# Second graph convolution: rows to DRAM bank by bank, gathered rows handed to the matmuls in five groups

## The chip, the cores and the metric

The kernel runs on one core of one Trainium2 chip. The metric is the device time of one execution in microseconds (us). Everything below that is read from a trace comes from one profiled execution of the kernel before the change.

## What is computed

Four graph layers run one after the other on 3125 nodes of 128 features and 103125 edges, each behind a layer norm and with a residual. The change touches the third layer alone, two graph convolutions with a small network behind them:

```python
def gcn_conv(feat, src, dst, W, b):
    n = feat.shape[0]
    norm_src = _deg_norm(src, n)
    norm_dst = _deg_norm(dst, n)
    h = feat * norm_src[:, None]
    if W.shape[0] > W.shape[1]:
        h = h @ W
        agg = jax.ops.segment_sum(h[src], dst, num_segments=n)
    else:
        agg = jax.ops.segment_sum(h[src], dst, num_segments=n)
        agg = agg @ W
    return jax.nn.relu(agg * norm_dst[:, None] + b)
h = gcn_conv(feat, src, dst, W1, b1)      # W1: 128 x 256
h = gcn_conv(h, src, dst, W2, b2)         # W2: 256 x 128
z = jax.nn.elu(h @ fc1_w + fc1_b)
return z @ fc2_w + fc2_b
```

The first convolution sums over edges and then multiplies by W1; the second multiplies by W2 and then sums over edges.

## The kernel before

The 3125 nodes are padded to 3200, that is NB = 25 blocks of 128 nodes. The sum over edges is a dense product: an earlier stage has counted the edges between every pair of nodes in a 3200 x 3200 table in DRAM (`c.counts`), and `sums` (lines 2043 to 2050) multiplies, for each of the 25 source blocks, the block's rows (stationary, 128 x 128) with 128 rows of the table (moving, 1600 KB). The products of all blocks accumulate in seven PSUM banks (BANKS = 7, four node blocks a bank, one in the last). `sums` runs twice: `sums(0, work)` for the first convolution, `sums(1, work)` for the second, each of 25 x 7 matmuls in f32, which the trace records as 14 entries a block.

The rows of the table come through a ring of four buffers (`edges`, RING_OF = 4, loop at line 2019): SP issues the load for step n as soon as step n - 4 has been multiplied (semaphore `edges_used`). So four loads stand ready in front of each pass, and after that one load is issued for each block that PE finishes.

Between the two passes lies a chain. DVE moves the sums out of PSUM (`move_sums`, line 2119), PE multiplies with W1 (line 2061), ACT applies bias and relu (line 2093), PE multiplies with W2, bank by bank (line 2067, `second_made` after each bank), and DVE scales each bank into `res` (line 2134, `second_kept` after each bank). The rows of `res` are in natural node order, while the rows of the count table are in another order (by rank), so the rows have to be permuted. This is done through DRAM: ACT waits for all seven banks, then writes the whole of `res` to `c.table_h` in one DMA of 1600 KB (lines 2095 to 2097); POOL waits for that DMA (line 2038) and gathers the rows back into `work` with 25 indirect DMAs, one for each block of 128 rows (`gather_rows`, line 708; the DMA is issued in line 711); PE waits until all 25 have landed (line 2071: `second_in` at `z.stored` = 16 x 25) and begins the second pass.

Behind the second pass DVE moves the sums out again, PE multiplies with fc1, DVE and ACT form the elu, PE multiplies with fc2 and DVE adds the result to `x`. The fourth layer begins behind a barrier of all engines. Before `sums(1, work)`, PE also waits for `second_kept` (line 2070), because the pass writes the PSUM banks that DVE has to have read.

Semaphores of a layer are taken from a pool (`top.sem`) and cleared together at the layer's end (`Semaphores.__exit__`, line 595, between two barriers).

Of the kernel before, what the change touches and what calls it, by code (L numbers as in the profile page):

```python
# [5 lines left out]
P = 128  # L6
# [575 lines left out]
class Semaphores:  # L582
# [8 lines left out]
    def sem(self, name):  # L591
        self.held.append(self.nc.alloc_semaphore(name=name))
        return self.held[-1]
# [107 lines left out]
def scatter_rows(pool, z, perm, table, rows, sem, blocks=None):  # L701

    for b in blocks or range(z.blocks):
        pool.indirect_dma_start(table[:, :], bass.IndirectOffsetOnAxis(ap=perm[:, b, 0:1], axis=0),  # L704
                                rows[:, b, :], None).then_inc(sem, 16)


def gather_rows(pool, z, perm, table, rows, sem):

    for b in range(z.blocks):  # L710
        pool.indirect_dma_start(rows[:, b, :], None, table[:, :],
                                bass.IndirectOffsetOnAxis(ap=perm[:, b, 0:1], axis=0)).then_inc(sem, 16)
# [1249 lines left out]
def graph_convolution(nc, top, z, c, a, x, h, res, work):  # L1962
# [3 lines left out]
    NB = z.blocks  # L1966
    WHOLE = NB * P
    WIDE = 2 * D
    RING_OF = 4
    BANKS = -(-NB // 4)  # L1970
    with ExitStack() as ctx:
        def sb(name, shape, dt=F32):
            return ctx.enter_context(nc.sbuf_tensor(name, shape, dt))

        sem = top.sem
# [15 lines left out]
        sum_moved = sem("l2_sum_moved")  # L1991
        hidden_made, hidden_ready = sem("l2_hidden_made"), sem("l2_hidden_ready")
        second_made, second_kept = sem("l2_second_made"), sem("l2_second_kept")
        second_out, second_in = sem("l2_second_out"), sem("l2_second_in")
        order = sem("l2_order")
        fc1_made, low_ready, exp_ready, fc1_ready = (sem("l2_fc1_made"), sem("l2_low_ready"), sem("l2_exp_ready"),
                                                     sem("l2_fc1_ready"))
# [7 lines left out]
        def columns_of(t):  # L2005
            return slice(512 * t, min(512 * (t + 1), WHOLE))

        def width_of(t):
            return min(512, WHOLE - 512 * t)

        with nc.Block() as block:

            @block.sync
            def _(sp):
                for to, of in loads:
                    sp.dma_start(to, of).then_inc(weights_in, 16)
                for to, of in columns:
                    sp.dma_start(to, of, allow_slow_non_contiguous=True).then_inc(weights_in, 16)
                for n in range(2 * NB):
                    if n >= RING_OF:  # L2020
                        sp.wait_ge(edges_used, n - RING_OF + 1)
                    j = n % NB
                    sp.dma_start(edges[n % RING_OF][:, :], c.counts[j * P:(j + 1) * P, :]).then_inc(edges_in[n % RING_OF], 16)
                    if n == RING_OF:
                        sp.wait_ge(norms_ready, 3)
                        sp.dma_start(c.order_dram.rearrange("(b p) c -> p (b c)", p=P), norm[:, 2, :],
                                     allow_slow_non_contiguous=True).then_inc(norm_out, 16)
                        sp.wait_ge(norm_out, 16)
                        sp.dma_start(norm_row[:, :], c.order_dram.rearrange("n a -> a n")
                                     .to_broadcast([P, WHOLE])).then_inc(norm_in, 16)  # L2030
                    if n == 2 * RING_OF:
                        sp.wait_ge(x_out, z.stored)
                        sp.dma_start(x[:, :, :], c.table[0:z.rows, :].rearrange("(b p) d -> p b d", p=P)).then_inc(x_in, 16)

            @block.gpsimd
            def _(pool):
                scatter_rows(pool, z, c.perms[0], c.table, x, x_out)
                pool.wait_ge(second_out, 16)
                gather_rows(pool, z, c.perms[0], c.table_h, work, second_in)

            @block.tensor
            def _(pe):
                def sums(part, rows):
                    for j in range(NB):
                        n = part * NB + j
                        pe.wait_ge(edges_in[n % RING_OF], 16 * (n // RING_OF + 1))
                        for t in range(BANKS):
                            mm = pe.matmul(ps[:, t, 0:width_of(t)], rows[:, j, :], edges[n % RING_OF][:, columns_of(t)],
                                           start=(j == 0), stop=(j == NB - 1))
                        mm.then_inc(edges_used, 1)  # L2050

                pe.wait_ge(scaled_ready, 1)
                sums(0, work)
                pe.wait_ge(weights_in, arrived)
                pe.wait_ge(sum_moved, 1)
                for t in range(BANKS):
                    for k in range(2):
                        n = 2 * t + k
                        if n >= 8:
                            pe.wait_ge(hidden_ready, n - 7)  # L2060
                        pe.matmul(ps[:, n % 8, 0:width_of(t)], w1[:, k * P:(k + 1) * P], sumT[:, columns_of(t)],
                                  start=True, stop=True).then_inc(hidden_made, 1)
                pe.wait_ge(hidden_ready, 2 * BANKS)
                for t in range(BANKS):
                    for i in range(4 * t, min(4 * t + 4, NB)):
                        for k in range(2):
                            mm = pe.matmul(ps[:, t, (i % 4) * P:(i % 4 + 1) * P], hiddenT[:, k, i * P:(i + 1) * P],
                                           w2[:, k, :], start=(k == 0), stop=(k == 1))
                    mm.then_inc(second_made, 1)
                pe.wait_ge(second_kept, BANKS)  # L2070
                pe.wait_ge(second_in, z.stored)
                sums(1, work)
                pe.wait_ge(sum_moved, 2)
                for t in range(BANKS):
                    pe.matmul(ps[:, t, 0:width_of(t)], fc1[:, :], sumT[:, columns_of(t)],
                              start=True, stop=True).then_inc(fc1_made, 1)
                pe.wait_ge(fc1_ready, 1)
                for t in range(BANKS):
                    for i in range(4 * t, min(4 * t + 4, NB)):
                        mm = pe.matmul(ps[:, t, (i % 4) * P:(i % 4 + 1) * P], hiddenT[:, 1, i * P:(i + 1) * P],  # L2080
                                       fc2[:, :], start=True, stop=True)
                    mm.then_inc(fc2_made, 1)

            @block.scalar
            def _(act):
                act.wait_ge(norms_ready, 1)
                nc.scalar.activation(root[:, :, :], norm[:, :, :], ACT.Sqrt).then_inc(roots_ready, 1)
                act.wait_ge(weights_in, arrived)
                for t in range(BANKS):
                    for k in range(2):  # L2090
                        n = 2 * t + k
                        act.wait_ge(hidden_made, n + 1)
                        nc.scalar.activation(hiddenT[:, k, columns_of(t)], ps[:, n % 8, 0:width_of(t)], ACT.Relu,
                                             bias=b1[:, k:k + 1]).then_inc(hidden_ready, 1)
                act.wait_ge(second_kept, BANKS)
                act.dma_start(c.table_h[0:z.rows, :].rearrange("(b p) d -> p b d", p=P),
                              res[:, :, :]).then_inc(second_out, 16)
                act.wait_ge(low_ready, 1)
                nc.scalar.activation(hiddenT[:, 0, :], hiddenT[:, 0, :], ACT.Exp).then_inc(exp_ready, 1)

# [372 lines left out]
def program(nc, z, a, out):  # L2473
    with ExitStack() as ctx:
# [86 lines left out]
        with Semaphores(nc) as top:  # L2561
            normalize(nc, top, z, "n2", x, h, work, col)
            graph_convolution(nc, top, z, c, a, x, h, res, work)
# [56 lines left out]
```

## Time and profile before

| | us |
|---|---|
| median of three runs | 10129.99 |
| lowest and highest run | 10129.26 and 10130.12 |
| span of the profiled execution, first to last instruction | 10099.9 |
| median less span: what lies around the instructions | 30.1 |
| second pass over the count table (PE, line 2048), start to end | 8387.59 to 8523.77 |
| PE without work ahead of that pass | 40.4 |

The profile's times count from the first instruction, so 8387.59 is a place in the span. An entry of a timeline gives start, duration, engine, line of the kernel, operation, written tile <- read tiles, the count of instructions that the entry merges, and in brackets how long the engine had been idle and what released it. PE is the matmul, PEld the weight load beside it. "SPq" and "ACTq" are DMA issues on the queues of SP and ACT; what such an entry lasts is the issue, not the transfer. "To landing" is the time from the issue to the last byte's arrival. The page counts over the whole span; what matters here lies in some 400 us of it, so nearly all that follows is read from views that are cut to this stretch.

### The profile page before, as it was taken

The numbers are of one execution on the slowest core, as the hardware profiler recorded it, in microseconds if no ns is written. First come the engines' busy times: TensorE is split into PE (matmuls) and PEld (weight loads), VectorE is DVE, ScalarE is ACT, GpSimd is POOL, SyncE is SP. The second block draws the span as 40 slices with busy tenths as digits, with TensorE's granted clock in tenths as the row PEclk, the third lists the DMA queues.
The fourth block names the chain that finished last, engine by engine and source line by source line (L and its number), as shares of the span: only waits on it lengthen the run. The fifth ranks groups of instructions, "written<-read, shape, count | busy, mean of one in ns | idle before, by whom it ended". The sixth has DMA issues, their size and how long they took to land. (4 is left out here: it accounts for less than half of the span.)

```text
span 10099.9 us, 223997 instructions
## 1 busy us (share of the span) xinstructions
PE 6763.0 (67%) x64938; PEld 5493.7 (54%) x64939; DVE 7713.8 (76%) x22268; ACT 5829.3 (58%) x12483; POOL 6595.4 (65%) x5762
## 2 busy tenths in 40 slices
PE   3893986466665666656666588777878876466665
PEld 2892985355554555545555355555555533466664
DVE  9779776577776777767777799899989921677776
ACT  4224226466664666656666499889979910355553
POOL 0777762277776777767777488768768811666665
PEclk8555556678777787778878799999999988777777
DMA  0110116432222322223222322112112264222222
GB/s 24 55 45 13 56 46 213 155 52 53 53 53 45 51 53 53 53 44 52 52 52 53 48 56 57 53 48 59 53 47 56 56 216 160 47 46 47 46 46 43
DMA packets 423322, 633.77 MB, mean 63 GB/s; under 512 B 275623, under 2 KB 332417, under 8 KB 399513
## 3 DMA queue, kind: packets, MB, share of 16 engines
q0 software_dynamic: 192912, 386.73, 18.4%
q1 hardware_dynamic: 162912, 160.51, 5.1%
q10 hardware_dynamic: 67401, 85.32, 2.4%
q8 instruction: 50, 0.82, 0.0%
q14 instruction: 47, 0.39, 0.0%
HBM read 529.07 MB, written 104.66 MB: 63 GB/s over the span
## 5 line engine op out<-in xcount | busy, mean ns | idle before, releaser
L895 POOL DMA_INDIRECT l_land<-table,l_words x3744 | 3602.9, 962 | 1338.2 <-issue 1168.0
L1724 POOL DMA_INDIRECT ell<-gat_stage_pay,gat_stage_at x816 | 1696.5, 2079 | 261.9 <-issue 248.4
L1405 PE MATMUL left_product_ps<-k_w,messageT 128*128 128x128 f32 x5616 | 1047.5, 344 | 526.8 <-ACT messageT L1440 526.8
L1405 PEld LDWEIGHTS left_product_ps<-k_w,messageT 128*128 128x128 f32 x5616 | 884.1, 240 | 735.1 <-ACT messageT L1440 735.1
L2271 PE MATMUL rel_ps<-relation_parts,hot 128*128 128x128 bf16 x11328 | 836.1, 249 | 423.0 <-DVE hot L2370 423.0
L1399 PE MATMUL left_turned_ps<-ident,message 128*128 128x128 f32 x2808 | 564.7, 336 | 742.1 <-DVE message L1531 741.7
L1819 ACT COPY gat_probT<-gat_ps 128x512 f32<-128x512 f32 (+1 forms) x2100 | 1016.0, 552 | 74.6 <-PE gat_ps L1764 65.6
L2271 PEld LDWEIGHTS rel_ps<-relation_parts,hot 128*128 128x128 bf16 x11328 | 815.7, 115 | 444.2 <-DVE hot L2370 444.2
L244 POOL DMA_INDIRECT ell<-pay,position x816 | 841.7, 1031 | 290.7 <-issue 281.4
L1456 ACT ACTIVATE weighed<-kept,l_prob 128x128 f32 x2784 | 889.1, 391 | 59.1 <-ACT l_prob L961 58.9
L1399 PEld LDWEIGHTS left_turned_ps<-ident,message 128*128 128x128 f32 x2808 | 390.6, 174 | 842.5 <-DVE message L1531 839.0
L1452 ACT ACTIVATE right<-left_product_ps 128x512 f32<-128x512 f32 x702 | 417.7, 595 | 649.7 <-DVE l_score L1592 380.7
L295 PE MATMUL looked_ps<-count,loT_wide 128*128 (+1 forms) x3264 | 755.6, 384 | 48.9 <-issue 45.5
L295 PEld LDWEIGHTS looked_ps<-count,loT_wide 128*128 128x128 f32 x3264 | 744.6, 333 | 57.7 <-issue 54.9
L1391 PE MATMUL rel_ps<-relation_parts,hotT 128*128 128x256 bf16 x4248 | 773.0, 334 | 2.0 <-ACT hotT L1435 2.0
L1764 PE MATMUL gat_ps<-ident,gat_logit 128*128 128x128 f32 x3750 | 578.7, 286 | 269.8 <-ACT gat_logit L1811 248.3
L1764 PE MATMUL gat_ps<-ident,work 128*128 128x128 f32 x3750 | 573.6, 284 | 207.7 <-ACT work L1811 179.3
L1770 PE MATMUL gat_ps<-gat_probT,h 128*32 128x128 f32 x15000 | 704.4, 281 | 1.5 <-ACT gat_probT L1819 1.1
L981 DVE TENSOR_REDUCE part<-weighed 128x128 f32<-128x1024 f32 x348 | 667.5, 1918 | 27.1
L353 ACT CAST loT_wide<-loT 128x512 f32<-128x512 bf16 x408 | 251.9, 618 | 701.5 <-PE looked_ps L299 677.1
L1764 PEld LDWEIGHTS gat_ps<-ident,gat_logit 128*128 128x128 f32 x3750 | 408.1, 142 | 435.3 <-ACT gat_logit L1811 289.2
L1592 DVE CUSTOM_DVE_ANT_0 product<-right,left_now 128x128 f32<-128x128 f32 x2784 | 623.8, 287 | 8.6
(333 smaller groups left out, 15791.1 us busy)
## 6 DMA issues: line engine op xcount, KB each, us to landing
gcn_edges<-counts SPq DMA_DIRECT2D x50, 1600.0 KB, 7.9
l_land<-table,l_words POOLq DMA_INDIRECT x3744
rows<-low_dram SPq DMA_DIRECT2D x34, 1536.0 KB
counts<-pair_turned_sb ACTq DMA_DIRECT2D x12, 3200.0 KB, 9.8
logs<-pair_logs ACTq DMA_DIRECT2D x12, 3200.0 KB, 18.2
ell<-pay,position POOLq DMA_INDIRECT x816
ell<-gat_stage_pay,gat_stage_at POOLq DMA_INDIRECT x816
l_words<-ell SPq DMA_DIRECT2D x476, 8.0 KB
```

What stands on the lines that cost most here:

```text
L244: pool.indirect_dma_start(c.ells[0][:, :], bass.IndirectOffsetOnAxis(ap=position[:, 0, t:t + 1], axis=0), pay[:, t, :], None).then_inc(pla ...
L295: pe.matmul(looked_ps[r % HALVES][:, j, :], loT_wide[:, r % CAST, j, :], count[:, bass.ds(tile + j, 1), :].rearrange("p a n -> p (a n)"), ...
L895: pool.indirect_dma_start(self.land[:, p, s, :], None, table[:, :], bass.IndirectOffsetOnAxis(ap=self.words[:, p, s, 0:1], axis=0)).then_i ...
L1391: mm = pe.matmul(rel_ps[:, pair, :].rearrange("p s d -> p (s d)"), hotT[:, k * (H // 2) + j, :], parts[:, t, :, :].rearrange("p s d -> p ( ...
L1399: mm = pe.transpose(messageT_ps[:, k * H + j, :], message[:, k * H + j, :], c.ident[:, :])
L1405: mm = pe.matmul(right_ps[:, k * H + j, :], messageT[:, k, j, :], k_w[:, :], start=True, stop=True)
L1456: last = nc.scalar.activation(weighed[:, s, :], kept[:, bass.ds(n % 2, 1), s, :].rearrange("p a d -> p (a d)"), ACT.Copy, scale=soft.prob[ ...
L1724: pool.indirect_dma_start(c.ells[1][:, :], bass.IndirectOffsetOnAxis(ap=stage_at[n % 2][:, t:t + 1], axis=0), stage_pay[n % 2][:, t, :], N ...
L1764: mm = pe.transpose(ps[:, q % 4, r * P:(r + 1) * P], logit[t % 2][:, j * P:(j + 1) * P], c.ident[:, :])
L1770: mm = pe.matmul(ps[C * r:C * (r + 1), 4 + t % 2, 0:P], xs[:, 4 * q + r, t * C:(t + 1) * C], probT[:, q % 4 * 4 + r, :], start=(q == 0), s ...
L1819: nc.scalar.copy(probT[:, q % 4 * 4:q % 4 * 4 + rows_of(q), :].rearrange("p r d -> p (r d)"), ps[:, q % 4, 0:rows_of(q) * P]).then_inc(mov ...
L2271: mm = pe.matmul(rel_ps[:, k * H + s, :], hot[:, k, g, s, :], parts[:, g, t, :], start=(g == 0 and t == 0), stop=(g == PARTS - 1 and t == 2))
```

## The change

The write of `res` to `c.table_h` is cut into seven DMAs, one for each bank, and ACT issues each when DVE has scaled that bank. POOL waits for all seven. The 25 gathers are the same as before and are issued in the same order; they signal five semaphores, five gathers each, instead of one. PE no longer waits for all 25 ahead of the pass: it waits for the first five ahead of block 0, for the next five ahead of block 5, and so on.

```diff
+    GROUP_OF = 5
+    GROUPS = -(-NB // GROUP_OF)
...
-        second_out, second_in = sem("l2_second_out"), sem("l2_second_in")
+        second_out, second_in = sem("l2_second_out"), [sem(f"l2_second_in{g}") for g in range(GROUPS)]
...
                 scatter_rows(pool, z, c.perms[0], c.table, x, x_out)
-                pool.wait_ge(second_out, 16)
-                gather_rows(pool, z, c.perms[0], c.table_h, work, second_in)
+                pool.wait_ge(second_out, 16 * BANKS)
+                for b in range(NB):
+                    pool.indirect_dma_start(work[:, b, :], None, c.table_h[:, :],
+                                            bass.IndirectOffsetOnAxis(ap=c.perms[0][:, b, 0:1], axis=0)
+                                            ).then_inc(second_in[b // GROUP_OF], 16)
...
                 def sums(part, rows):
                     for j in range(NB):
                         n = part * NB + j
+                        if part and j % GROUP_OF == 0:
+                            pe.wait_ge(second_in[j // GROUP_OF], 16 * min(GROUP_OF, NB - j))
                         pe.wait_ge(edges_in[n % RING_OF], 16 * (n // RING_OF + 1))
...
                 pe.wait_ge(second_kept, BANKS)
-                pe.wait_ge(second_in, z.stored)
                 sums(1, work)
...
-                act.wait_ge(second_kept, BANKS)
-                act.dma_start(c.table_h[0:z.rows, :].rearrange("(b p) d -> p b d", p=P),
-                              res[:, :, :]).then_inc(second_out, 16)
+                for t in range(BANKS):
+                    act.wait_ge(second_kept, t + 1)
+                    act.dma_start(c.table_h[columns_of(t), :].rearrange("(b p) d -> p b d", p=P),
+                                  res[:, 4 * t:min(4 * t + 4, NB), :]).then_inc(second_out, 16)
                 act.wait_ge(low_ready, 1)
```

## Rows read from the trace of the kernel before

**Rows 1.** The page's 40 slices of 252 us: what the DMA engines moved.

```profile
GB/s 24 55 45 13 56 46 213 155 52 53 53 53 45 51 53 53 53 44 52 52 52 53 48 56 57 53 48 59 53 47 56 56 216 160 47 46 47 46 46 43
```

**Rows 2.** Timeline of PE alone, 8150 to 8560 us.

```profile
8207.40 110.67 PE L2048 MATMUL gcn_ps<-gcn_edges,work 128*128 128x512 f32 x280 [10.69 <-DMA gcn_edges<-counts]
...
8322.23 12.68 PE L2061 MATMUL gcn_ps<-gcn_sumT,w 128*128 128x512 f32 x28 [4.16 <-DVEq L2126]
8335.76 11.43 PE L2067 MATMUL gcn_ps<-w,gcn_hiddenT 128*128 128x128 f32 x100 [0.85 <-ACT gcn_hiddenT L2093]
8387.59 136.18 PE L2048 MATMUL gcn_ps<-gcn_edges,work 128*128 128x512 f32 x350 [40.40 <-issue]
8529.74 7.84 PE L2075 MATMUL gcn_ps<-gcn_sumT,fc 128*128 128x512 f32 x14 [5.97 <-DVEq L2126]
```

**Rows 3.** Timeline of all engines between the two passes, 8318 to 8400 us.

```profile
8337.85 0.69 DVE L2134 TENSOR_TENSOR res<-gcn_ps,gcn_norm 128x512 f32<-128x512 f32 x1 [15.79 <-PE gcn_ps L2067]
8339.64 0.69 DVE L2134 TENSOR_TENSOR res<-gcn_ps,gcn_norm 128x512 f32<-128x512 f32 x1 [1.10 <-PE gcn_ps L2067]
...
8346.78 0.89 DVE L2134 TENSOR_TENSOR res<-gcn_ps,gcn_norm 128x512 f32<-128x512 f32 x2 [1.10 <-PE gcn_ps L2067]
8347.70 0.39 ACTq L2096 DMA_DIRECT2D table_h<-res  x1
...
8355.07 0.98 POOL L711 DMA_INDIRECT work<-table_h,perm  x1 [164.58 <-DMA table_h<-res]
...
8360.12 0.94 POOL L711 DMA_INDIRECT work<-table_h,perm  x1 [0.30 <-issue]
...
8385.08 0.95 POOL L711 DMA_INDIRECT work<-table_h,perm  x1 [0.30 <-issue]
```

**Rows 4.** DMA issues, 8335 to 8390 us: KB each, median us to landing.

```profile
table_h<-res ACTq DMA_DIRECT2D x1, 1600.0 KB, 7.1
work<-table_h,perm POOLq DMA_INDIRECT x25, 2.5
```

**Rows 5.** DMA issues of the whole span, two shorter plain writes to DRAM.

```profile
table_h<-pair_x_now POOLq DMA_DIRECT2D x5, 320.0 KB, 3.9
...
table<-zero SPq DMA_DIRECT2D x1, 64.0 KB, 1.6
```

**Rows 6.** Stretches: length, busy time of PE, PEld, DVE, ACT, POOL, granted clock, DMA share, GB/s.

```profile
8207.40:8214.00 6.60, 6.60 (x9) 2.84 (x10) 0.00 (x0) 0.00 (x0) 0.00 (x0) 0.55 1.00 429
8214.00:8318.00 104.00, 104.00 (x273) 48.40 (x271) 0.00 (x0) 0.00 (x0) 0.00 (x0) 1.00 0.89 330
...
8322.20:8326.20 4.00, 3.97 (x6) 1.68 (x7) 0.00 (x0) 1.19 (x2) 0.00 (x0) 0.57 0.36 150
...
8387.60:8391.00 3.40, 3.40 (x5) 1.48 (x6) 0.00 (x0) 0.00 (x0) 0.00 (x0) 0.52 0.00 0
8391.00:8523.80 132.80, 132.77 (x347) 61.79 (x345) 0.00 (x0) 0.00 (x0) 0.00 (x0) 1.00 0.71 259
```

**Rows 7.** Timeline of all engines, 8400 to 8600 us: the last 20 table loads.

```profile
8400.21 102.42 SPq L2023 DMA_DIRECT2D gcn_edges<-counts  x20
```

**Rows 8.** DMA queue shares of 16 engines: loads alone (8400 to 8500), gathers alone (8355 to 8387).

```profile
q1 hardware_dynamic: 2659, 30.15, 83.4%
...
q0 software_dynamic: 791, 1.64, 18.9%
```

**Rows 9.** All instructions of the table's buffers `gcn_edges`, last line: the 50 loads.

```profile
DMA to landing us min/median/max: 6.6/7.9/20.3
```

**Rows 10.** Timeline of all engines, 8150 to 8320 us: POOL's slowest indirect DMA, and DVE beside it.

```profile
8157.14 3.49 DVE L2117 TENSOR_TENSOR work<-h,gcn_norm 128x3200 f32<-128x3200 f32 x1
8157.27 4.18 POOL L704 DMA_INDIRECT table<-x,perm  x1 [0.30 <-issue]
```

**Rows 11.** Timeline of DVE: the same instruction at the end of two attention layers; then all three.

```profile
6526.20 0.25 DVE L1939 TENSOR_TENSOR gat_inverse<-gat_denom 128x100 f32<-128x100 f32 x1
...
7322.40 0.25 DVE L1939 TENSOR_TENSOR gat_inverse<-gat_denom 128x100 f32<-128x100 f32 x1
...
L1939 DVE TENSOR_TENSOR gat_inverse<-gat_denom x3: 252/252/252, 6526.2 to 8120.3; 128x100 f32<-128x100 f32 x3
```

**Rows 12.** Timeline of DVE and of SP behind the second pass.

```profile
8523.81 3.88 DVE L2122 TENSOR_TENSOR gcn_sumT<-gcn_ps,gcn_norm_row 128x512 f32<-128x512 f32 x7 [176.13 <-PE gcn_ps L2048]
...
8554.46 1.05 DVE L2156 TENSOR_TENSOR x<-x,gcn_ps 128x512 f32<-128x512 f32 x2 [0.21 <-PE gcn_ps L2080]
...
8556.94 0.38 SPq L2463 DMA_DIRECT2D table<-x  x1
```

## The prediction

> **What bounds the kernel now.** The page's slices come first: the bytes moved stand out in slices 32 and 33 (216 and 160 GB/s against some 50 around them) [rows 1]; this is the layer that streams the count table, and the changed lines lie in it. Its engines are not bound by one resource all through, so I then read PE's own timeline there [rows 2]. The reader is to see one engine working in long blocks with gaps, and the largest gap between the two passes: 40.40 us with no matmul ahead of the second pass, which ends at 8387.59 + 136.18 = 8523.77. Behind the pass DVE starts 0.04 us later and the rest of the layer follows in order up to the next layer's first DMA at 8556.94 [rows 12]. So a microsecond less of gap is a microsecond less of kernel, as long as the pass itself takes no longer.
>
> The timeline of all engines shows what fills the gap [rows 3]. DVE has the last bank in `res` at 8346.78 + 0.89 = 8347.67; ACT issues the write of 1600 KB at 8347.70; it needs 7.1 us to land [rows 4], that is 8354.8, and POOL starts 0.27 us behind it at 8355.07. Then come 25 gathers, the fifth starting at 8360.12, the last at 8385.08: 1.249 us from one to the next. Each lands 2.5 us after its start, and PE starts 2.51 us after the last one's. Two waits, then: 7.4 us for the write, 32.5 us for the gathers, during which the 16 DMA engines are mostly free (18.9% busy with gathers, rows 8).
>
> **Five groups.** PE now needs five gathers instead of 25 to begin: 8385.08 - 8360.12 = **24.96 us** earlier, if the rest keeps up [rows 3]. It does by a wide margin. One block of the pass takes 5.373 us: twenty loads are issued, one for each finished block, within 102.42 us, of which the last issue is 0.33, and (102.42 - 0.33) / 19 = 5.373 [rows 7]. Five blocks last 26.9 us, five gathers 6.2 us. The second group is there 6.2 us after the first and is needed 26.9 us after it or later, and each further group has 20.6 us more in hand. No engine has anything queued behind the four added PE waits but the matmuls themselves; they pass at once. A wait that passes has no visible price here: PE already waits for a table buffer at each of the 25 blocks and is busy for 132.77 of 132.80 us [rows 6].
>
> What the early start collides with is the table loads: they start when the first block is done, some 8 us into the pass, and about a dozen of the later gathers run beside them. Loads alone take 83.4% of the DMA engines for 19 loads in 100 us, 4.39 us each; 25 gathers alone take 18.9% of 32 us, 6.05 us, so 20 take 4.84 us [rows 8]. If all of this pushed the loads back, they would be 4.84 us late once; a load is issued three blocks, 16.1 us, before it is needed and lands within 7.9 us (median) [rows 9], so 8.2 us are in hand and the 0.98 us left free in each block makes up for it in five blocks. I take 0; 4.84 us is the end of the range. The Trainium skill bears on this ("DMA: Bandwidth & Descriptors", "Issuing engines are not separate DMA queues"): DMAs of all engines run on the same 16 DMA engines and interleave. By it the gathers get no lane of their own, and the sum would be at the 4.84 us end only if the ring had no lead.
>
> And if the gathers are the ones held up: the slowest indirect DMA of the stretch kept POOL for 4.18 us, beside a long DVE instruction [rows 10]. At 4.18 + 0.30 a group of five would take 22.4 us, still less than 26.9; and DVE rests in this part, from the last bank to the pass's end. The slowest landing of a load, 20.3 us [rows 9], is less than the 20.6 + 2.5 us of the second group too. Cost 0.
>
> **Bank by bank.** The seven writes are paced by DVE, which finishes a bank every 1.79 us [rows 3]. What counts is the end: bank 5 is in `res` at 8346.78 + 0.69 = 8347.47, is issued at 8347.50, and bank 6 (64 KB) after that issue of 0.39 us, at about 8347.93. The nearest rows for their landing are 1.6 us for a plain write of 64 KB from SP, 3.9 us for 320 KB from POOL, 7.1 us for 1600 KB from ACT [rows 4, 5]. On the line through the two hardware-issued ones 256 KB takes 1.6 + 192/1536 x 5.5 = 2.3 us: bank 5 lands at 8349.8, bank 6 at 8349.5. With the same 0.27 us POOL starts at 8350.1 instead of 8355.07, a gain of **5.0 us**. Ends: 5.3 if both take 1.6 us, 3.4 if bank 5 takes the 3.9. ACT's six added issues (6 x 0.39 = 2.3 us) stand before its next work, an exponential that waits for the second pass: hidden, and free even if they were late by 100 us.
>
> A rule of the Trainium skill speaks against this part ("DMA: Bandwidth & Descriptors", "Rules for kernel authors"): join small transfers into one large one, since each pays a fixed cost, about 2.0 us by the page, and under 64 KB that is most of it. The one short row, 1.6 us for 64 KB, is below that figure. By the page the seven would cost 14 us in fixed parts, and the sum would lose up to some 5 us of the gain if these were paid one after the other. That case is a rival below, priced from rows.
>
> **PE's clock.** After a rest PE begins at about half of its full rate: 0.52 for 3.4 us, 0.57 for 4.0 us, 0.55 for 6.6 us, then 1.00 [rows 6] (1.2 and 2.4 GHz). What a start costs: the second pass takes 136.18 against 25 x 5.373 = 134.33, 1.85 us more, after 40.40 us of rest; the first pass's 20 blocks take 110.67 against 107.46, 3.21 us more, after 10.69 us [rows 2]. The new rest is about 10.5 us (8347.19 to 8357.67), so I take the nearer row: **1.36 us lost**; ends 0 and 1.36.
>
> **Semaphores.** Four more are cleared at the layer's end. From DVE's last instruction to the next layer's first DMA, two barriers included, lie 8556.94 - 8555.51 = 1.43 us [rows 12] for the thirty semaphores that the layer takes before the change; four thirtieths of it, **0.2 us**, is my estimate, 0 the other end.
>
> **The rest of the kernel** is moved as a whole. Its loops can fall otherwise against their DMAs: from the second to the third attention layer's end the same code takes 797.9 us, from the first to the second 796.2 [rows 11], 1.7 us or 0.2% apart. On the 1543 us behind the layer that is 3.3 us to either side; I take 0.
>
> **The sum** against the profiled execution: POOL starts at 8350.1, the fifth gather 5.05 us later, PE 2.51 us after that at 8357.67; 134.33 + 3.21 us later the pass ends at 8495.2 instead of 8523.77. 24.96 + 5.0 - 1.36 = 28.6, less 0.2: 28.4 us off the span of 10099.9. The 30.1 us around the span stay, so the same comes off the median: 10129.99 - 28.4 = **10101.6 us**, 0.28%.
>
> **The rivals.**
> - *Writes in series.* Each bank's write begins only when the one before has landed: from 8338.57, six of 2.3 and one of 1.6 us, the last at 8354.0, POOL at 8354.2; 4.1 us of the gain go. Time 10105.7. For it: one queue. Against: of the loads on SP's one queue, several of them in flight at a time, none took over 20.3 us, where five of 6.6 us in series would take 33 [rows 9]. With the 4.84 us of collision on top it is 10110.5.
> - *The groups don't hold.* PE starts as late as ever because the signals of the gathers only arrive together. Only the writes' 5 us are left, 10125. Against: each gather has a landing of its own, 2.5 us [rows 4].
> - *The clock stays down.* The place is the second pass: if PE, after the shorter rest and with POOL's gathers beside it, stayed at half rate, each 5.373 us block would cost 5.373 us more; the gain is used up after six blocks, the kernel slower by over 0.2% from ten on, and for the whole pass it is 10101.6 + 134.3 - 3.2 = 10232.7. For it: three of three starts here begin low. Against: all three are at 1.00 within 7 us and the two that open a pass stay there for over 100 us [rows 6].
>
> **How the numbers follow.** 0.2% is 20.3 us, about what a measurement of this kernel can tell from no change. Forecast (gain of 24 to 32 us) 0.79; series writes or collision, gain still over 20.3, 0.11; the two together, or a loss in the rest of the kernel, that leave less than 20.3, 0.04; groups that don't hold 0.04; the clock 0.02. Faster 0.90, same 0.08, slower 0.02. Low end: 24.96 + 5.3 + 3.3 = 33.6 us of gain, 10096.4, rounded to 10096.5. High end: both partial losses, 10110.5, rounded up to 10111.
>
> **What would show it.** In the changed profile: PE's rest ahead of the second pass is 10 to 11 us; POOL starts its gathers within 3 us of DVE's last bank, and still takes 1.25 us for each; the second pass takes 136 to 138 us with no gap at blocks 5, 10, 15 and 20; the next layer starts 28 us earlier. Wrong: a pass over 139 us with PE waiting for the table or for a group (the collision is real), POOL starting after 8352 (the writes are), or a fourth layer whose own length has changed by more than 3 us.

## The result, and the profile after

The changed kernel takes 10095.98 us (median of 19 runs) against 10129.82 us for the kernel before (19 runs in the same comparison): a ratio of 0.9965, 95% interval 0.9956 to 0.9973. It is faster by 33.8 us, where 28.4 were forecast. The forecast's ratio, 10101.6 / 10129.99 = 0.9972, lies inside that interval; the measured time lies 0.5 us below the low end of the stated range, 10096.5.

PE's timeline of the changed kernel, answering to [rows 2]:

```profile
8221.76 109.41 PE L2055 MATMUL gcn_ps<-gcn_edges,work 128*128 128x512 f32 x280 [12.55 <-DMA gcn_edges<-counts]
...
8350.08 11.43 PE L2074 MATMUL gcn_ps<-w,gcn_hiddenT 128*128 128x128 f32 x100 [0.85 <-ACT gcn_hiddenT L2099]
8372.32 136.07 PE L2055 MATMUL gcn_ps<-gcn_edges,work 128*128 128x512 f32 x350 [10.80 <-issue]
```

The rest ahead of the second pass is 10.80 us where it was 40.40, and the pass is one entry of 136.07 us: no wait at blocks 5, 10, 15 or 20. All engines between the passes, answering to [rows 3]:

```profile
8361.11 0.89 DVE L2141 TENSOR_TENSOR res<-gcn_ps,gcn_norm 128x512 f32<-128x512 f32 x2 [1.10 <-PE gcn_ps L2074]
...
8364.61 0.98 POOL L2042 DMA_INDIRECT work<-table_h,perm  x1 [161.07 <-DMA table_h<-res]
...
8369.65 0.94 POOL L2042 DMA_INDIRECT work<-table_h,perm  x1 [0.30 <-issue]
...
8394.62 0.94 POOL L2042 DMA_INDIRECT work<-table_h,perm  x1 [0.30 <-issue]
```

DVE's last bank ends at 8361.11 + 0.89 = 8362.00, POOL starts 2.61 us later (7.40 before), the fifth gather starts 5.04 us after that, and PE 2.67 us after the fifth. The last gather starts at 8394.62, 22 us into the pass. The DMA issues from 8345 to 8500 us, answering to [rows 4] (KB each, median us to landing):

```profile
gcn_edges<-counts SPq DMA_DIRECT2D x21, 1600.0 KB, 8.0
table_h<-res ACTq DMA_DIRECT2D x6, 256.0 KB, 2.3
work<-table_h,perm POOLq DMA_INDIRECT x25, 3.8
table_h<-res ACTq DMA_DIRECT2D x1, 64.0 KB, 2.1
```

A bank of 256 KB lands in 2.3 us, and the collision is there too: the median gather lands 3.8 us after its start, where it was 2.5, because about half of them, those from 8379 us on, now run beside the table loads (from 8379 to 8397 us the median gather lands after 5.2 us).

The layer's ends are on SP's timeline: its first load, and the next layer's first DMA.

```profile
8168.40 0.82 SPq L2018 DMA_DIRECT2D w<-in_w  x2
...
8541.52 0.38 SPq L2470 DMA_DIRECT2D table<-x  x1
```

That is 373.12 us. In the kernel before the layer ends at 8556.94 [rows 12], and its first load is

```profile
8155.35 0.82 SPq L2016 DMA_DIRECT2D w<-in_w  x2
```

which makes 401.59 us. **The layer itself is 28.5 us shorter**, where 28.4 were forecast. That the two agree to 0.1 us is in part luck: the forecast start of PE, 1.36 us dearer, did not come (the pass takes 136.07 us, where 137.5 were added up), but from the layer's first load to the end of the W2 matmuls, in code that the change does not touch, this execution took 193.11 us and the one before 191.84, 1.27 us more. But the layer begins 13 us later than in the trace of before, in code that the change does not touch, and the two spans, 10099.9 and 10087.8, differ by only 12.1 us; the next layer starts 15.4 us earlier in the trace, not the 28 that the prediction gave as a sign. The trace of one execution does not give the difference of the medians, and the medians do not give the 28.5. What lies between them is the question for the experiments.

**Theory A:** the change is worth what its layer lost; the rest is scatter of stages that it does not touch. **Theory B:** the change also makes the other stages about 5 us shorter, and 33.8 is its true worth. Beside these, the parts of the sum and the rivals of the prediction were tried one by one.

### The profile page after: what moved, and what is told of

Read it like the earlier page. It is cut to its first block and busy times, and to the rows that moved or that the text cites. A ratio compares the mean times of both kernels' runs of the same rounds, so it can differ in the third digit from the quotient of the medians.

```text
span 10087.8 us, 224007 instructions
## 1 busy us (share of the span) xinstructions
PE 6762.9 (67%) x64938; PEld 5490.8 (54%) x64939; DVE 7707.3 (76%) x22268; ACT 5829.7 (58%) x12483; POOL 6589.1 (65%) x5762
```

## The experiments

The ratios, each with the kernel before on the same chip in the same series of runs. There were four series, in which the kernel before had medians of 10129.82 (the first comparison), 10096.62 (e1 to e4, chip 0), 10103.68 (e5 to e8, chip 7) and 10098.00 us (e9 to e11, chip 13); which chip the first one ran on is not known. The ratio and its interval come from all runs of a series; the ratio can differ by 0.0003 from that of the two medians. The two kernels e7 and e8 ran only once each (10077.05 and 10069.57 us), so no time of theirs is compared and only their profiles are read.

| kernel | median, us | ratio | 95% interval |
|---|---|---|---|
| the change, first comparison | 10095.98 | 0.9965 | 0.9956 to 0.9973 |
| e4 the change | 10068.58 | 0.9972 | 0.9960 to 0.9983 |
| e6 the change | 10070.15 | 0.9969 | 0.9956 to 0.9981 |
| e9 the change | 10075.49 | 0.9974 | 0.9964 to 0.9983 |
| e1 the kernel before | 10096.42 | 0.9997 | 0.9988 to 1.0006 |
| e11 the kernel before | 10101.67 | 1.0004 | 0.9995 to 1.0013 |
| e2 bank writes only | 10091.20 | 0.9996 | 0.9987 to 1.0005 |
| e3 groups only | 10068.93 | 0.9974 | 0.9965 to 0.9983 |
| e5 graded groups | 10069.84 | 0.9966 | 0.9954 to 0.9978 |
| e10 graded groups | 10068.01 | 0.9973 | 0.9962 to 0.9983 |

And from the profiled execution of each kernel: the layer by SP's timeline, PE's rest and the second pass by PE's timeline, and the span less the layer, which is the time of all stages that no kernel here touches. The last column compares executions of different series too.

| profile | layer | rest | second pass | untouched stages |
|---|---|---|---|---|
| before | 401.59 | 40.40 | 136.18 | 9698.3 |
| e1 before | 401.73 | 40.50 | 136.61 | 9697.3 |
| e11 before | 401.25 | 40.42 | 136.09 | 9695.8 |
| e2 bank writes only | 398.02 | 35.65 | 137.22 | 9692.4 |
| e3 groups only | 377.57 | 15.56 | 136.68 | 9705.5 |
| change | 373.12 | 10.80 | 136.07 | 9714.7 |
| e4 change | 373.05 | 10.64 | 137.37 | 9693.6 |
| e6 change | 370.06 | 10.63 | 136.09 | 9690.9 |
| e9 change | 373.28 | 10.71 | 137.25 | 9696.6 |
| e5 graded groups | 368.08 | 5.73 | 136.96 | 9699.8 |
| e10 graded groups | 367.78 | 5.69 | 136.88 | 9698.1 |
| e7 writes in series | 378.76 | 15.49 | 137.12 | 9696.3 |
| e8 ring of three | 374.62 | 10.69 | 137.60 | 9693.0 |

### The kernel before against itself, twice (e1, e11)

No edit.

> The kernel before, unchanged, against itself. Theory A (the change is worth the 28.5 us that its own layer became shorter, and the rest of the measured 33.8 us is scatter of stages that it does not touch): ratio 1.000 with an interval that holds 1 and is about as wide as that of the change (some 0.0015); in the profile the convolution layer lasts 401 to 402 us again, while the two attention stages in front of it and the stage behind it differ from the first profile by several us (the profile of the changed kernel had them 2.7, 8.9 and 3.3 us longer). Theory B (the change also makes the other stages about 5 us shorter): those stages come within 1 us of the first profile of the kernel before.

> The kernel before against itself once more. Theory A: ratio 1.000 with an interval that holds 1; rest ahead of the pass 40.4 to 40.5 us, the layer 400 to 402 us, the untouched stages anywhere from 9685 to 9715 us.

Measured: 0.9997 (0.9988 to 1.0006) and 1.0004 (0.9995 to 1.0013). An unchanged kernel is thus known to 0.09%, 9 us, either way from this many runs. The layer came out at 401.73 and 401.25 us, within 0.5 us of the first profile; the untouched stages at 9697.3 and 9695.8. That these came within 1 to 2.5 us of the first profile's 9698.3 looks like B for e1, but its stages one by one do not: against the first profile the attention over relations took 3833.7 instead of 3839.9 us, the graph attention 2416.7 instead of 2417.6, and the code behind the layer 1549.9 instead of 1543.0. Two differences of 6 to 7 us cancel, and theory A had expected stages that differ by several microseconds.

### The two parts alone (e2, e3)

The first has only the bank writes (against the kernel before), the second only the groups (against the changed one).

```diff
-                pool.wait_ge(second_out, 16)
+                pool.wait_ge(second_out, 16 * BANKS)
...
-                act.wait_ge(second_kept, BANKS)
-                act.dma_start(c.table_h[0:z.rows, :].rearrange("(b p) d -> p b d", p=P),
-                              res[:, :, :]).then_inc(second_out, 16)
+                for t in range(BANKS):
+                    act.wait_ge(second_kept, t + 1)
+                    act.dma_start(c.table_h[columns_of(t), :].rearrange("(b p) d -> p b d", p=P),
+                                  res[:, 4 * t:min(4 * t + 4, NB), :]).then_inc(second_out, 16)
```

> Only the write in seven banks; PE still waits for all 25 gathers. Theory A: POOL starts 2.4 to 2.7 us behind DVE's last bank instead of 7.4, the layer is 4.5 to 5.3 us shorter than 401.6, ratio 0.9995. Rival 'writes in series': POOL starts about 6.5 us behind the last bank, the layer about 1 us shorter.

```diff
-                pool.wait_ge(second_out, 16 * BANKS)
+                pool.wait_ge(second_out, 16)
...
-                for t in range(BANKS):
-                    act.wait_ge(second_kept, t + 1)
-                    act.dma_start(c.table_h[columns_of(t), :].rearrange("(b p) d -> p b d", p=P),
-                                  res[:, 4 * t:min(4 * t + 4, NB), :]).then_inc(second_out, 16)
+                act.wait_ge(second_kept, BANKS)
+                act.dma_start(c.table_h[0:z.rows, :].rearrange("(b p) d -> p b d", p=P),
+                              res[:, :, :]).then_inc(second_out, 16)
```

> Only the five groups; one write of 1600 KB as before. Theory A: POOL starts 7.4 us behind the last bank, PE 7.5 us after that, rest ahead of the second pass 15.4 to 15.6 us, the pass 136 to 137.6 us, the layer 23.5 to 25.5 us shorter than 401.6, ratio 0.9975 to 0.9977. Rival 'groups don't hold': nothing.

PE's timeline of the first, then of the second:

```profile
8376.05 137.22 PE L2048 MATMUL gcn_ps<-gcn_edges,work 128*128 128x512 f32 x350 [35.65 <-issue]
```

```profile
8366.24 136.68 PE L2055 MATMUL gcn_ps<-gcn_edges,work 128*128 128x512 f32 x350 [15.56 <-issue]
```

Against a rest of 40.44 (the mean of the three profiles of the kernel before) the writes take 4.8 us off it and the groups 24.9; together 29.7, and the changed kernel's rest is 10.70 (mean of four), 29.7 less. The parts add up. The layer of e2 is only 3.6 us shorter, less than was expected, because its second pass took 1 us more than that of before; what that is comes below. By the times, e2 cannot be told from no change (0.9996), and e3 can (0.9974).

### The change three more times (e4, e6, e9)

No edit.

> The changed kernel again, unchanged. Theory A: the layer lasts 372 to 375 us again, and the ratio to the kernel before is 0.9972 within its interval (28.5 us); the sum of the untouched stages lies anywhere within some 20 us of the earlier profiles. Theory B: ratio 0.9966 or lower and the untouched stages shorter than those of the kernel before in the same call.

> The changed kernel once more, unchanged, for more runs beside the kernel before. Theory A: the layer 372.5 to 374.5 us, ratio 0.9972 with an interval that holds it. Theory B (the change also shortens the untouched stages by some 5 us): ratio 0.9966 or lower again, as in the first comparison.

> The changed kernel a fourth time. In the profiles so far the untouched stages together took 9697 to 9698 us in the kernel before and 9691 to 9715 us with the change: no sign that the change shortens them, and a spread of 24 us. Theory A: the layer 370 to 374 us, the untouched stages anywhere from 9685 to 9715, and over all comparisons the gain centres on 28.5 to 31.5 us. Theory B: the gain stays at 33 us or more and the untouched stages come out below 9693.

The gains by the medians are 28.0, 33.5 and 22.5 us, beside 33.8 in the first comparison; the mean of the four is 29.5. The layer is 373.05, 370.06 and 373.28 us, on average with the first 372.4, that is 29.1 us less than the 401.5 of the kernel before. Two readings speak against theory B. The four gains scatter around the layer's own saving, not around 33.8, although one of the three repeats, e6, came out as high as the first. And the untouched stages took 9692.4 to 9698.3 us in the four profiles without groups (mean 9696.0) and 9690.9 to 9714.7 in the nine with them (mean 9698.7): if anything 2.7 us more, not 5 less; without the 9714.7 of the first series it is 9696.7, no difference worth naming. So theory A is the better supported, with this limit: each gain is known to some 10 us either way and a profile's untouched stages scatter by several, so an effect of a few microseconds on the other stages is below what these runs can tell.

### A start with fewer rows (e5, e10)

The same five semaphores, over groups of 1, 2, 4, 8 and 10 gathers.

```diff
-    GROUP_OF = 5
-    GROUPS = -(-NB // GROUP_OF)
+    STARTS = [0, 1, 3, 7, 15, NB]
+    GROUPS = len(STARTS) - 1
+    GROUP = [g for g in range(GROUPS) for _ in range(STARTS[g], STARTS[g + 1])]
...
-                                            ).then_inc(second_in[b // GROUP_OF], 16)
+                                            ).then_inc(second_in[GROUP[b]], 16)
...
-                        if part and j % GROUP_OF == 0:
-                            pe.wait_ge(second_in[j // GROUP_OF], 16 * min(GROUP_OF, NB - j))
+                        if part and j in STARTS:
+                            pe.wait_ge(second_in[GROUP[j]], 16 * (STARTS[GROUP[j] + 1] - j))
```

> The changed kernel with the same five semaphores over groups of 1, 2, 4, 8 and 10 gathers instead of five of 5. Theory A (PE only needs its first rows to begin; a block takes 5.37 us, a gather 1.25): PE starts with the first gather's landing, 4 x 1.25 = 5.0 us earlier, rest ahead of the pass 5.6 to 5.8 us, the pass 136 to 137.5 us with no gap, the layer 367.5 to 369 us, ratio to the kernel before 0.9967. Rival (the gathers that now run beside the table loads hold PE up at a group's edge): gaps in the pass of 1 us or more, pass over 138 us.

> The kernel with groups of 1, 2, 4, 8 and 10 again, beside the change. Theory A: rest ahead of the second pass 5.6 to 5.8 us, pass 136 to 137.5 us, 4 to 6 us less than the change by the profile (rest and pass together 142 to 143.3 against 146 to 148); by the times that is 0.05%, which an interval of 0.1% to either side cannot tell.

PE's timeline of e5, then the last line of the view of `work` in it, from 8340 to 8400 us (the 25 gathers):

```profile
8350.74 136.96 PE L2056 MATMUL gcn_ps<-gcn_edges,work 128*128 128x512 f32 x350 [5.73 <-issue]
```

```profile
DMA to landing us min/median/max: 2.5/5.3/8.8
```

PE's rest is 5.0 us shorter than in the changed kernel, as expected, and PE still meets no wait, although a gather now lands up to 8.8 us after its start. The layer is 368.08 and 367.78 us, 4.5 less than the changed kernel's mean. The ratios, 0.9966 and 0.9973, do not tell it from the change: 5 us are half of what the intervals leave open. By the profiles it is the better of the two; by the times that is not shown.

### Writes in series (e7)

```diff
                     act.dma_start(c.table_h[columns_of(t), :].rearrange("(b p) d -> p b d", p=P),
                                   res[:, 4 * t:min(4 * t + 4, NB), :]).then_inc(second_out, 16)
+                    act.wait_ge(second_out, 16 * (t + 1))
```

> The changed kernel with ACT made to wait for each bank's write before it issues the next. If the writes overlap by themselves (theory A), this costs: six of 2.3 and one of 2.1 us from the first bank's end are 15.9 us, against 9.8 us from the first bank to the last, so POOL starts 6 to 7 us behind DVE's last bank instead of 2.6 and the layer is 3.5 to 4.5 us longer than 373.1. Rival (they run in series anyway): no change.

DVE's last bank, ACT's issues and POOL's first gather in its timeline:

```profile
8341.57 0.89 DVE L2142 TENSOR_TENSOR res<-gcn_ps,gcn_norm 128x512 f32<-128x512 f32 x2 [1.09 <-PE gcn_ps L2074]
```

```profile
8333.36 15.08 ACTq L2103 DMA_DIRECT2D table_h<-res  x7
```

```profile
8349.90 0.98 POOL L2042 DMA_INDIRECT work<-table_h,perm  x1 [164.99 <-DMA table_h<-res]
```

The seven issues stretch over 15.08 us, where they take 9.86 without the added wait, and POOL starts 7.44 us behind DVE's last bank (8342.46) instead of 2.61. The rest ahead of the pass is 15.49 us, 4.8 more. So the writes of the changed kernel do overlap, and the rival of the prediction falls: forced into series they cost the whole gain of the split. The expectation of 6 to 7 us was low, because each step costs 2.45 us (six steps in 15.08 us less the last issue), of which the landing is 2.3, and it had counted the landing alone.

This is also where the rule on joining small transfers can be read against runs (the Trainium skill, "DMA: Bandwidth & Descriptors", "Rules for kernel authors"). The fixed cost of about 2.0 us that the prediction gives beside it stands in another section there ("Anatomy of one DMA — SWDGE (gpsimd) path"), fitted for DMAs that GpSimd issues. The writes here, issued by ACT, come near it: the 64 KB write took 2.1 us behind the 256 KB one in the changed kernel and 1.5 us alone in e7. Joining does not pay here, since the seven costs lie beside DVE's work and beside each other, and only the last one is waited for. The rule is tested in part only, as it puts the mark at 64 KB and six of the seven writes are of 256 KB.

### A shorter ring (e8)

```diff
-    RING_OF = 4
+    RING_OF = 3
```

> The changed kernel with three buffers for the table instead of four, so that a load is issued two blocks (10.7 us) ahead of its use instead of three (16.1). Theory A (the collision of gathers and loads is real but hidden by the ring's lead): a load takes 7 to 8.4 us, the 2.3 to 3.7 us of lead left are less than the 4.84 us that the gathers can take, so PE waits for the table 0 to 3 us in the first eight blocks of the second pass and no more behind them; pass 136 to 140 us. Rival (no collision worth naming): the second pass is 136 to 137.5 us with no wait for the table.

PE's timeline, and the loads of the second pass:

```profile
8348.74 137.60 PE L2055 MATMUL gcn_ps<-gcn_edges,work 128*128 128x512 f32 x350 [10.69 <-issue]
```

```profile
DMA to landing us min/median/max: 6.6/7.1/9.1
```

No wait for the table, though a load is now issued only two blocks, 10.7 us, ahead of its use. The slowest load landed within 9.1 us. The pass, 137.60 us, lies where both readings of the expectation all but meet, so the run does not decide between them. What the collision costs the loads is read from the other profiles, in the first four loads of the second pass, beside which the late gathers run. Their median landing is 7.2 to 7.5 us in the four profiles whose gathers are over by then, and 7.1 to 9.1 us in the eight with groups and a ring of four (8.1 in the changed kernel); the slowest of them took 8.8 us without gathers beside it (e1) and 10.9 with them (e5). So the loads pay too, by nearly 1 us in the middle and 2 us at worst, which is less than the 4.84 us that the prediction kept as its end. The 16.1 us of lead of the ring of four hide it all. The 10.7 us of three buffers hid it in this one execution, but two of the others (e4, e5) had loads of 10.6 and 10.9 us, about as long as that lead.

## Why the prediction was right or wrong, point by point

**The gap and what fills it: right.** PE's rest, the write and the gathers were the path; with each shortened, the pass starts earlier and nothing else takes its place.

**Five groups, 24.96 us: right.** Measured alone 24.9, so the rival in which the groups don't hold falls. The four added waits of PE pass at once, in every profile.

**Bank by bank, 5.0 us: right to 0.2.** Measured alone 4.8. The 256 KB write landed in the 2.3 us that the line between the two rows gave; the 64 KB one took 2.1 instead of 1.6.

**PE's clock, 1.36 us lost: the reading was wrong, the size small.** The prediction took a short rest to mean a dearer start, from two rows. Over the 13 second passes a start costs 1.7 to 3.3 us above 134.33, whatever the rest: 1.85, 2.28 and 1.76 after 40.4 to 40.5 us, 2.89 after 35.7, 2.35 and 2.79 after 15.5, 1.74, 3.04, 1.76 and 2.92 after 10.6 to 10.8 in the changed kernel, 3.27 in e8, 2.63 and 2.55 after 5.7. The changed kernel's stretch at the low level, and what follows (length, busy time of PE, PEld, DVE, ACT, POOL, granted clock, DMA share, GB/s):

```profile
8372.32:8376.00 3.68, 3.68 (x5) 1.67 (x6) 0.00 (x0) 0.00 (x0) 2.77 (x4) 0.59 0.21 53
8376.00:8420.00 44.00, 44.00 (x116) 20.52 (x115) 0.00 (x0) 0.00 (x0) 15.00 (x16) 1.00 0.83 297
```

Worked out from the first row, PE is at the low level for 3.0 us here. In e8 the granted clock is 0.50 for the first 3.26 us and 0.65 for the next 4.00, which makes 6.1 us: twice as long, and about twice the excess (3.27 against 1.74). So the excess goes with the time at the low level, and it differs from one execution to the next by as much as the two rows differed. The Trainium skill says so too ("TensorE: Matmul & The Clock Gate", "What's actually happening"): how many matmuls run slow at the start varies between runs of one kernel, and is not to be fitted to a count. The traces agree: e6 and e9, the same kernel after the same rest, have 1.76 and 2.92 us. The rival in which the clock stays down fell: in every second pass the granted clock is 1.00 from the seventh microsecond on at the latest.

**Collision, 0 us: right** for the pass, which met no wait; the loads themselves landed up to 2 us later, which the ring's lead hides.

**Semaphores, 0.2 us: wrong**, though it hardly counts. From DVE's last instruction to the next layer's first DMA lie 1.43 to 1.46 us in all 13 profiles, with four more semaphores and without: they cost less than 0.03 us.

**The 30.1 us around the span: wrong.** The prediction subtracted the span of one execution from the median of others and took the rest for work around the instructions. Each later profile has its own time beside it: 10089.77 us for a span of 10087.8, 10100.95 for 10099.0, 10099.02 for 10097.1. Around the span lie 2 us, in every timed run. The other 28 are the difference between that execution and those three runs; none of the 19 runs of the first comparison is as short as it was, the shortest being 10114.85. It did no harm to the sum, since a constant falls out, but it was the hint that executions differ by far more than the three runs showed.

**The rest of the kernel, 3.3 us to either side: this is the step that failed.** It was sized from two attention layers of one execution that differed by 1.7 us, it counted only the 1543 us behind the layer and put the 8155 us ahead of it at nothing without a reason, and the three runs, within 0.9 us of each other, seemed to confirm that executions repeat. In the changed kernel's trace the code behind the layer took 3.3 us more than in the trace of before, and the code ahead of it 13.05 us more. The prediction had named a change of over 3 us behind the layer as a sign of being wrong. It cannot serve as one: the unchanged kernel took 1543.0, 1549.9 (e1) and 1543.0 us (e11) there, and the change 1546.3, 1543.3, 1546.4 and 1542.9. Executions do not repeat: the 19 runs of the changed kernel reach from 10085.49 to 10105.27, and the untouched stages of the 13 profiles from 9690.9 to 9714.7, 24 us. Two medians of some ten to thirty runs can then differ by chance by some 9 us either way, which is the interval that e1 and e11 show. Around 10101.6 that is 10092 to 10111; with it the range would have held the time. In size this one term equals the two losses that the high end allows together (8.9 us), and the prediction spent its care on those.

What scatters can be read in part. The graph attention stage (in front of the layer) takes 2414.7 to 2426.4 us, and its time goes with PE's busy time for the same 23565 instructions. The changed kernel and e8, the two ends (columns as above):

```profile
5742.00:8168.40 2426.40, 1866.03 (x23565) 1350.82 (x23565) 2263.18 (x1425) 2065.96 (x3648) 1815.63 (x891) 0.97 0.21 53
```

```profile
5731.30:8145.95 2414.65, 1856.09 (x23565) 1345.97 (x23565) 2262.85 (x1425) 2067.24 (x3648) 1816.89 (x891) 0.97 0.20 54
```

DVE, ACT and POOL are busy for the same time within 2 us; PE is 9.9 us longer in the first. Over the 13 profiles the stage's length and PE's busy time have a correlation of 0.97; in the attention over relations, which spreads from 3828 to 3846 us, it is 0.70 (0.75 with POOL's), and in the code behind the layer -0.64, where the length goes with DVE's busy time (0.78). For the graph attention this fits starts of uneven length, as in the second pass, summed over many bursts; it was not tried by an experiment and stays an argument, and for the other stages it does not hold or is not the whole.

**What stays open:** whether the 5 us by which the first comparison exceeds the layer's saving hold anything but chance. Its interval, 27 to 45 us of gain, holds 28.5 as it holds 33.8. Of the three comparisons after it one repeats the size of the gain (33.5, with a layer 31.5 us shorter in its profile) and two do not (28.0 and 22.5), and no profile shows a stage in which an excess could lie.

## What to carry to other kernels

When one engine waits for a batch and then uses it piece by piece, compare the rate at which the pieces arrive (here 1.25 us) with the rate at which they are used (5.37 us): if they arrive faster, the wait need only cover the first piece, and the rest of the batch's time comes off the path, here 25 us for five semaphores and 30 us for a graded first group. A long transfer at the end of a paced producer can be split for the same reason: only the last piece is waited for. And before a range is drawn for an effect of 0.3%, look for the scatter of whole executions: compare a profile's span with the runs' times, and do not take three runs that agree for a measure of it.

## What the runs showed of the hardware that was not expected

- The same kernel without any change had medians of 10096.6 to 10129.8 us in four series of runs, 33 us apart, as much as the whole effect; three of them, on three different chips, lie within 7.1 us of each other. Only ratios within one series are of use.
- Gathers of 64 KB from POOL beside 1600 KB loads from SP: over all 25 gathers the median landing rises from 2.5 to 3.8 us, over those beside the loads to 5.2 (8.8 at most, in e5). The loads beside them land after 8.1 us in the median of the changed kernel, where it was 7.2 to 7.5, and after 10.9 at most in any profile (e5), where it was 8.8 (e1). The short transfers pay for most of the collision, but not for all of it.
- A PE start after a rest costs 1.7 to 3.3 us here, and the rest's length, from 5.7 to 40.5 us, does not order it.
